# Output adds split in two and a bias split moved on chip, in a fused state-space and mixture-of-experts kernel

**Profiler page.** The page is one execution under the profiler, slowest core; times in us unless marked ns, Lnnn a source line. Parts: engine busy times, 40 slices in busy tenths (PEclk is TensorE's granted clock), DMA queues, the critical chain, the costliest instruction groups (busy, mean ns, idle before and its releaser), DMA issues.

```text
span 3705.7 us, 61710 instructions
## 1 busy us (share of the span) xinstructions
PE 3108.7 (84%) x16292; PEld 2058.0 (56%) x16292; DVE 3599.6 (97%) x2155; ACT 2596.6 (70%) x4949; POOL 3254.2 (88%) x1331
## 2 busy tenths in 40 slices
PE   7776888888888888888888888888888888888887
PEld 4354555555555555555555555555555555555554
DVE  6787999999999999999999999999999999999998
ACT  3345777777777777777777777777777777777776
POOL 0017999999999999999999999999999999999997
PEclk9888999999999999999999999999999999999999
DMA  9975556655656556555666555565656555565656
GB/s 323 347 134 158 164 156 174 183 136 157 173 175 184 162 157 173 160 154 165 172 180 183 161 164 157 158 172 164 172 164 183 172 162 140 173 174 162 174 162 175
DMA packets 332283, 644.66 MB, mean 174 GB/s; under 512 B 49510, under 2 KB 204157, under 8 KB 331712
## 3 DMA queue, kind: packets, MB, share of 16 engines
q1 hardware_dynamic: 252304, 538.77, 45.5%
q0 software_dynamic: 54560, 85.27, 12.9%
q10 hardware_dynamic: 25104, 16.91, 2.0%
HBM read 515.57 MB, written 142.82 MB: 178 GB/s over the span
## 4 chain that ended last, share of the span: by engine, by line
issue 34%; DVE 25%; PE 13%; POOL 10%; ACT 5%; DMA 4%; DVEq 1%; ACTq 1%; POOLq 0%; SPq 0%
DVE h L1293 18%; DVE hc L1281 7%; PE bank L665 7%; POOL u L1084 6%; PE bank L656 3%; ACT bank L825 2%; DMA dtx<-dtx_rows 2%; PE bank L613 2%; POOL xg L1026 1%; POOL out_rows L1038 1%; ACT ht L868 1%; DMA out_rows<-o_sb,sidx 1%; PE bank L507 1%; POOL dt_n L1004 1%; DMA out_rows<-y_sb 1%
## 5 line engine op out<-in xcount | busy, mean ns | idle before, releaser
L1084 POOL TENSOR_TENSOR u<-dtx,b_sb 128x2048 f32<-128x2048 f32 x512 | 2427.3, 4741 | 19.8 <-DMA dtx<-dtx_rows 13.3
L1293 DVE TENSOR_TENSOR_SCAN h<-bank,u 128x1024 f32<-128x1024 f32 x1024 | 2286.1, 2270 | 17.6 <-POOL u L1084 17.3
L825 ACT ACTIVATE bank<-dt,a_neg 128x1024 f32<-128x1024 f32 x1026 | 1134.6, 1108 | 396.7 <-DVE h L1293 379.8
L656 PE MATMUL bank<-xgt,w_sb 128*128 128x256 f32 x4096 | 1009.1, 389 | 217.5 <-ACT ht L868 212.4
L1281 DVE TENSOR_TENSOR hc<-h,bank 128x2048 f32<-128x2048 f32 x514 | 1160.7, 2258 | 2.4 <-ACT bank L900 1.7
L656 PEld LDWEIGHTS bank<-xgt,w_sb 128*128 128x128 f32 x4096 | 738.0, 190 | 562.7 <-issue 482.5
L665 PE MATMUL bank<-w_sb,ht 128*128 128x256 f32 x4096 | 972.7, 392 | 49.6 <-ACT o_sb L887 49.6
L665 PEld LDWEIGHTS bank<-w_sb,ht 128*128 128x128 f32 x4096 | 789.1, 197 | 252.4 <-issue 148.3
L868 ACT ACTIVATE ht<-bank,b_sb 128x256 f32<-128x256 f32 x1024 | 424.1, 464 | 291.4 <-PE bank L656 291.4
L613 PE MATMUL bank<-hc,rsum 128*32 128x512 f32 x4112 | 547.6, 605 | 1.2 <-DVE hc L1281 1.2
L1038 POOL DMA_INDIRECT out_rows<-o_sb,sidx x258 | 415.2, 1609 | 52.0 <-issue 35.3
(11 more groups left out here) (125 smaller groups left out, 1831.8 us busy)
## 6 DMA issues: line engine op xcount, KB each, us to landing
b_sb<-bc_rows SPq DMA_DIRECT2D x258, 512.0 KB, 4.3
c_sb<-bc_rows SPq DMA_DIRECT2D x258, 512.0 KB
dt<-dt_rows SPq DMA_DIRECT2D x132, 512.0 KB, 6.5
dtx<-dtx_rows SPq DMA_DIRECT2D x132, 512.0 KB, 7.0
w_sb<-w SPq DMA_DIRECT2D x18, 1024.0 KB, 5.5
dt_rows<-dt_n SPq DMA_DIRECT2D x137, 128.0 KB, 3.9
dtx_rows<-dtx_n SPq DMA_DIRECT2D x137, 128.0 KB
dt<-x SPq DMA_DIRECT2D x33, 512.0 KB, 8.7
```

The costliest lines, as they stand in the source:

```text
L656: mm = pe.matmul(m_ps[:, c, :], w1_sb[:, kk, ch * P:(ch + 1) * P], xgt[:, kk, :], start=(kk == 0), stop=(kk == KD - 1))
L825: act.activation(a_ps[k % 2], dt[:, k % GPP, :], ACT.Exp, scale=a_neg[:, col:col + 1]).then_inc(a_ready, 1)
L1084: pool.tensor_tensor(u[:, gp:gp + 2, :], dtx[:, gp:gp + 2, :], b_sb[:, j, :].unsqueeze(1).to_broadcast([P, 2, S]), ALU.mult).then_inc(u_re ...
L1293: dve.tensor_tensor_scan(h[:, k, :], a_ps[k % 2], u[:, k % UB, :], 0.0, ALU.mult, ALU.add).then_inc(scan_done, 1)
```

**Old kernel.**

- time, median of 3 runs: 3707.43 us (3707.28 to 3709.37)
- profiled execution: 3707.43 us, span 3705.7 us
- busy: VectorE (DVE): 3599.6 us, 97%
- busy: GpSimd (POOL): 3254.2 us, 88% (95% to 96% from 500 us on)
- busy: TensorE (PE): 3108.7 us, 84%
- busy: ScalarE (ACT): 2596.6 us, 70%
- granted TensorE clock, mean: 0.979
- DMA, first 50 us: 16 engines 94% busy, 293 GB/s
- 400 to 3690 us: VectorE waiting for u of GpSimd: 5.3 us, 10 times, longest 0.9 us
- 400 to 3690 us: GpSimd's product waiting for dtx rows: 12.7 us

**Computes.**

```python
def step(h, inp):
    x_t, dt_t, b_t, c_t = inp
    A_bar = jnp.exp(A[None] * dt_t[..., None])
    h = A_bar * h + (dt_t * x_t)[..., None] * b_t[:, None, :]
    y = jnp.einsum('bdn,bn->bd', h, c_t) + D_skip * x_t
...
h = jax.nn.relu(jnp.einsum('ecd,edh->ech', disp, w1) + b1[:, None, :])
out = jnp.einsum('ech,ehd->ecd', h, w2) + b2[:, None, :]
gathered = out[idx_k, loc_c]
y = jnp.einsum('tk,tkd->td', gates_k * valid, gathered)
...
x = L0_attn_x
xn = _layernorm(x, axis=-1)
x = x + _L0_attn_ref(xn, ...) + _L0_ffn_ref(xn, ...)
```

**Patch.** b2 now comes by a broadcast DMA into 65 partitions of the buffer of w2, GpSimd splits it there in wide operations that use the idle tile ht, and one-row copies put the three parts into rows 0, 32 and 64 of b2_parts, whose other rows are zero; the DRAM tensor and its DMAs are gone, and the first load of w2 waits for the split. The output add is made in two halves, in the second and third step of each sequence: each takes one half of y_sb in tiles of 128 tokens, so that its rows in DRAM are 1 KB long instead of 4 KB, and the transposes of y read contiguous columns.

```diff
--- before.py
+++ after.py
@@ -62,7 +62,6 @@
     xnt_d = nc.dram_tensor("xn_transposed", [KD, P, T], F32, kind="Internal").ap()
     bc_d = nc.dram_tensor("bc_rows", [4 * 2 * N, S], F32, kind="Internal").ap()
     dt_d = nc.dram_tensor("dt_rows", [2 * D, S], F32, kind="Internal").ap()
-    b2_d = nc.dram_tensor("b2_rows", [3, E * D], BF16, kind="Internal").ap()
     dtx_d = nc.dram_tensor("dtx_rows", [2 * D, S], F32, kind="Internal").ap()
 
     def groups(a):
@@ -98,10 +97,9 @@
         bcw = sb("bcw", [P, KD, 2 * N])
         bcb = sb("bcb", [2 * N, 1])
         b1_sb = sb("b1_sb", [P, (E + 1) * HC])
-        b2_parts = sb("b2_parts", [3, (E + 1) * D], BF16)
-        ones_h = sb("ones_h", [3, P], BF16)
-        b2_rest = sb("b2_rest", [P, E * D // P])
-        b2_cut = sb("b2_cut", [P, 3, E * D // P], BF16)
+        BR = 65
+        b2_parts = sb("b2_parts", [BR, (E + 1) * D], BF16)
+        ones_h = sb("ones_h", [BR, P], BF16)
         w1_sb = sb("w1_sb", [P, KD, H])
         w2_sb = sb("w2_sb", [P, HC, D])
 
@@ -163,6 +161,8 @@
         xgt = sb("xgt", [P, KD, SL])
         ht = sb("ht", [P, HC, SL])
         o_sb = sb("o_sb", [P, 2, SJ, D])
+        b2_rest = w2_sb[0:BR].rearrange("p c d -> p (c d)")
+        b2_high, b2_mid = (ht[0:BR, i * HC // 2:(i + 1) * HC // 2, :].bitcast(BF16).rearrange("p c s -> p (c s)") for i in range(2))
 
 
         y_ps = bank[:, 0:2, :]
@@ -180,8 +180,6 @@
         consts_in = sem("consts_in")
         weights_in = sem("weights_in")
         b2_split = sem("b2_split")
-        b2_out = sem("b2_out")
-        b2_in = sem("b2_in")
         bc_filled = sem("bc_filled")
         x_in = [sem(f"x_in{i}") for i in range(U)]
         stats_done = sem("stats_done")
@@ -300,7 +298,7 @@
             for dst, src in ((a_neg[:], log_a), (dtw[:], dt_wt.rearrange("(k p) e -> p k e", p=P)), (dtb[:], dt_b),
                              (bcw[:], bc_wt.rearrange("(k p) e -> p k e", p=P)), (bcb[:], bc_b),
                              (b1_sb[:, 0:E * HC], b1_t), (b1_sb[:, E * HC:(E + 1) * HC], b1_t[:, 0:HC]),
-                             (b2_rest[:], b2.rearrange("(p c) -> p c", p=P))):
+                             (b2_rest, b2.partition_broadcast(BR))):
                 sp.dma_start(dst, src).then_inc(weights_in, 16)
 
 
@@ -381,6 +379,7 @@
                 sp.dma_start(outf[i * rows:(i + 1) * rows].rearrange("(p r) d -> p (r d)", p=P),
                              xf[i * rows:(i + 1) * rows].rearrange("(p r) d -> p (r d)", p=P)).then_inc(base_out, 16)
             load_w1(0)
+            sp.wait_ge(b2_split, 8)
             load_w2(0)
             with sp.Fori(0, NG) as q:
                 sp.wait_ge(bcv_done, q + 1)
@@ -583,8 +582,7 @@
 
 
             pe.wait_ge(map_cleared, 1)
-            pe.wait_ge(b2_in, 16 * 2)
-            pe.wait_ge(b2_split, 1)
+            pe.wait_ge(b2_split, 8)
             pe.wait_ge(weights_in, 16 * 8)
             pe.wait_ge(xnt_in, 32)
             with pe.Fori(0, NG) as q:
@@ -616,8 +614,7 @@
 
             def turn_y(th):
                 for tb in range(TB):
-                    mm = turn(y_ps[:, th, tb * P:(tb + 1) * P],
-                              y_t[:, th, :].rearrange("c (p j) -> c j p", j=TB)[:, tb, :], True)
+                    mm = turn(y_ps[:, th, tb * P:(tb + 1) * P], y_t[:, th, tb * P:(tb + 1) * P], True)
                 mm.then_inc(yt_turned, 1)
 
             def add_skip(par, gh, th):
@@ -947,7 +944,7 @@
                             up_out(2)
                             if ng == 0:
                                 if gh == 1:
-                                    act.wait_ge(y_out, 16 * (b + 1))
+                                    act.wait_ge(y_out, 16 * 2 * (b + 1))
                                 y_up(0, 1 - gh, 2 * hf + 1)
                             lay_gather()
                         if k == 4:
@@ -970,7 +967,7 @@
                             lay_scatter()
             act.wait_ge(hc_done, 4 * STEPS + 2)
             act.activation(c_ps, c_sb[:, 1, HALF:S], ACT.Copy).then_inc(c_ready, 1)
-            act.wait_ge(y_out, 16 * B)
+            act.wait_ge(y_out, 16 * 2 * B)
             for th in range(2):
                 y_down(th, 4 * STEPS + th + 1 + NSUM0)
                 y_up(th, 1, 2 * 2 * B + th + 1)
@@ -982,18 +979,20 @@
             pool.memset(o_sb[:], 0.0).then_inc(zeroed, 1)
             pool.memset(y_sb[:], 0.0).then_inc(zeroed, 1)
 
+            pool.memset(b2_parts[:], 0.0)
             pool.memset(ones_h[:], 1.0).then_inc(b2_split, 1)
             pool.wait_ge(weights_in, 16 * 8)
-            for r in range(3):
-                pool.tensor_copy(b2_cut[:, r, :], b2_rest[:]).then_inc(b2_split, 1)
-                pool.wait_ge(b2_split, 2 * r + 2)
-                if r < 2:
-                    pool.tensor_tensor(b2_rest[:], b2_rest[:], b2_cut[:, r, :], ALU.subtract).then_inc(b2_split, 1)
-                    pool.wait_ge(b2_split, 2 * r + 3)
-            pool.dma_start(b2_d.rearrange("r (p c) -> p r c", p=P), b2_cut[:]).then_inc(b2_out, 16)
-            pool.wait_ge(b2_out, 16)
-            pool.dma_start(b2_parts[:, 0:E * D], b2_d).then_inc(b2_in, 16)
-            pool.dma_start(b2_parts[:, E * D:(E + 1) * D], b2_d[:, 0:D]).then_inc(b2_in, 16)
+            pool.tensor_copy(b2_high, b2_rest).then_inc(b2_split, 1)
+            pool.wait_ge(b2_split, 2)
+            pool.tensor_tensor(b2_rest, b2_rest, b2_high, ALU.subtract).then_inc(b2_split, 1)
+            pool.wait_ge(b2_split, 3)
+            pool.tensor_copy(b2_mid, b2_rest).then_inc(b2_split, 1)
+            pool.wait_ge(b2_split, 4)
+            pool.tensor_tensor(b2_rest, b2_rest, b2_mid, ALU.subtract).then_inc(b2_split, 1)
+            pool.wait_ge(b2_split, 5)
+            for part, (row, src) in enumerate(((0, b2_high), (32, b2_mid), (64, b2_rest))):
+                pool.tensor_copy(b2_parts[row:row + 1, 0:E * D], src[row:row + 1, :])
+                pool.tensor_copy(b2_parts[row:row + 1, E * D:(E + 1) * D], src[row:row + 1, 0:D]).then_inc(b2_split, 1)
 
             def dt_sum(p, buf):
 
@@ -1038,13 +1037,10 @@
                 pool.indirect_dma_start(outf, rows, o_sb[:, buf, j, :], None, bounds_check=T - 1, oob_is_err=False,
                                         compute_op=ALU.add).then_inc(o_scattered, 16)
 
-            out_y = outf.rearrange("(b h p j) d -> b p h (j d)", b=B, h=2, p=P)
-            y_rows = y_sb[:].rearrange("p (h j) d -> p h (j d)", h=2)
-
-            def add_y(seq, h0, h1):
-
-                pool.dma_start(out_y[bass.ds(seq, 1), :, h0:h1].rearrange("a p h x -> (a p) h x"),
-                               y_rows[:, h0:h1], accum_op=ALU.add).then_inc(y_out, 16)
+            def add_y(hf, th):
+
+                pool.dma_start(groups(outf)[bass.ds(hf, 1)].rearrange("a p j d -> (a p) j d"),
+                               y_sb[:, th * TB:(th + 1) * TB, :], accum_op=ALU.add).then_inc(y_out, 16)
 
             pool.wait_ge(gates_out, 16)
             pool.wait_ge(map_ready, 1)
@@ -1072,7 +1068,7 @@
                     st = b * SPS + s
                     gh, ng = s // HPB, s % HPB
                     hf = 2 * b + gh
-                    adds = gh == 0 and ng == 1
+                    adds = gh == 0 and ng in (1, 2)
                     for m in range(NPR):
                         j, gp = m // 2, 2 * (m % 2)
                         if gp == 0:
@@ -1084,10 +1080,10 @@
                         pool.tensor_tensor(u[:, gp:gp + 2, :], dtx[:, gp:gp + 2, :],
                                            b_sb[:, j, :].unsqueeze(1).to_broadcast([P, 2, S]), ALU.mult).then_inc(u_ready, 1)
                         if m == 0 and adds:
-                            pool.wait_ge(y_evac, 2 * hf + 3)
+                            pool.wait_ge(y_evac, 2 * hf + ng + 1)
                             pool.wait_ge(o_scattered, 16 * SJ * (st + 1))
                             settle(pool)
-                            add_y((b + B - 1) % B, 0, 2)
+                            add_y((hf + 2 * B - 2 + ng - 1) % (2 * B), ng - 1)
                         if m == 0:
                             gather(st + 1, (s + 1) % 2, 0)
                         if m == (1 if adds else 0):
@@ -1096,15 +1092,15 @@
                             dt_sum(NG + 1 + st, (s + 1) % 2)
                             dtx_part(NG + 1 + st, (b + 1 + (s + 1) // NG) % 2, (s + 1) % NG)
                         if m >= 2:
-                            scatter(st, (s + 1) % 2, m - 2, b + 1 if adds else None)
+                            scatter(st, (s + 1) % 2, m - 2, 2 * b + ng if adds else None)
 
             for j in range(SJ):
                 scatter(STEPS, 1, j, None)
             pool.wait_ge(o_scattered, 16 * SJ * (STEPS + 2))
             for th in range(2):
                 pool.wait_ge(y_evac, 2 * 2 * B + th + 2)
-                add_y(B - 1, th, th + 1)
-            pool.wait_ge(y_out, 16 * (B + 2))
+                add_y(2 * B - 2 + th, th)
+            pool.wait_ge(y_out, 16 * (2 * B + 2))
```

**Estimate beforehand.** GpSimd was taken to bound the loop, without slack against VectorE. The loop's 35 us, 1 to 2 us at the start and 2 us at the end made +38 us: 3745 us, range 3714 to 3768 us.

**Effect.** Run time went up by 0.95%.

The changed kernel took 3741.82 us (median of 4 runs, 3740.79 to 3744.49) beside 3707.36 us (median of 4) for the kernel before: 34.4 us more, a ratio of 1.0095 with a 95% interval of 1.0079 to 1.0111. The profiled execution (3743.84 us) has a span of 3742.1 us against 3705.7 us, 36.4 us more.

The account below looks back on a forecast made before the run.

Parts of the forecast that it names:

- GpSimd sets the loop's pace: Main loop: GpSimd needs 210.3 us a batch of eight steps, VectorE 209.9 us, so GpSimd has no slack left.
- A longer issue for more rows: Output adds in the loop: 512 rows take about 2.05 us to issue; with the second add, 2.9 us more a batch.
- Waits for dtx rows would shrink by 0.7 us a batch: Main loop: GpSimd's waits for fresh dtx rows, some 1.2 us a batch, absorb 0.7 us of the added issue time.
- The loop's term: Main loop: 2.9 us a batch for adds, less 0.7 us of waits, is 2.2 us times 16, 35 us.
- Two issues or more rows?: Output adds in the loop: the old add grows by 0.7 us, the new one costs 2.05 us plus a gap.
- The start, 1 to 2 us for a larger b2 load: Kernel start: b2 load grows from 8 KB to about 0.5 MB while DMA engines are full, 1 to 2 us.
- The end, 2 us: Kernel end: the last two output adds are issued 1.1 us slower each, 2 us.
- The rival of the forecast: Output adds: issue costs by bytes, two half-size adds cost hardly more, dtx waits absorb it; stays at 3710 us; same 0.08.

**Why the prediction was right in its time, and where its terms were off.**

The time was forecast as 3745 us and measured as 3741.82 us. The main cause was named and holds: GpSimd had no slack against VectorE in the loop, and the change gives it a second output add in each of the 16 sequences. Its terms were off in both directions, and the errors nearly cancel: that the time came out within 4 us is partly luck.

1. *GpSimd sets the loop's pace.* Right. The kernel before needed 210.44 us for a batch of eight steps (one sequence) where VectorE alone needs 8 x 26.24 = 209.9 us. The forecast had 210.3 us for GpSimd, but in it 1.2 us a batch for waits for fresh rows of dtx; the 12.7 us measured from 400 us on are 0.8 us a batch. With the loop part of the change alone (two adds, rows of 1 KB, contiguous transposes) put into the kernel before, it took 3737.99 us, 30.9 us more. In the whole change, cutting 0.5 us of GpSimd's work out of every step, with the adds untouched, gave back 20.4 us, and a batch fell from 212.20 to 210.69 us. VectorE waited 24.4 us for GpSimd's products from 400 us on, 5.3 us before, while its own pace (two scans and one product in 6.56 us) stayed as it was.

2. *A longer issue for more rows.* The mechanism exists, the size was wrong, and this is the term that was mis-sized most. I drew a line through two sizes (0.94 us for 128 rows, 1.31 us for 256) and read off 2.05 us for 512. Measured are 1.48 us in the median and 1.52 us in the mean, against 1.31 and 1.39 us for the one add before. The line doesn't hold, and it mixed two sizes of row: medians were 0.99 us for 128 rows of 4 KB, 1.31 us for 256 of 4 KB, 1.40 to 1.48 us for 512 of 1 KB and 1.67 us for 1024 of 1 KB. At equal bytes four times the rows cost 0.4 to 0.5 us. The gather behind an add starts 0.31 us after it, and 0.16 us after the product where there is no add, so an add costs 0.15 us beside its own time. The change then adds 2 x (1.52 + 0.15) - (1.39 + 0.15) = 1.8 us a batch, not the 2.9 us of the forecast.

3. *Waits for dtx rows would shrink by 0.7 us a batch.* They did not: from 400 us on GpSimd waited 12.7 us for them before and 16.4 us after. The loop's term was 2.2 us a batch, 35 us, in the forecast and 1.76 us a batch, 28 us, as measured: 1.1 us too much for the issues, and 0.7 us taken off for waits that did not shrink.

4. *Two issues or more rows?* The forecast let both count, and both do. Two adds with the old rows of 4 KB, with the number of DMA packets nearly unchanged, cost 16.3 us. Cutting their rows to 1 KB, together with the contiguous transposes, cost another 14.6 us, and the longer issues make 13 us of that. One add with rows of 1 KB cost 15.6 us, of which a third is the longer issue and the rest a wait of GpSimd ahead of it, 10.8 us in all, that the profile doesn't name and that the changed kernel has for 0.7 us only. So the packets as such, moving in the DMA engines, are not needed to explain the loop; GpSimd's time is. The contiguous transposes were not tried alone; a transpose of y on TensorE took 273 ns in the median with them and 284 ns without, so nothing speaks for a cost.

5. *The start, 1 to 2 us for a larger b2 load.* Wrong in cause and size. The delay was 8.1 us in the changed kernel, and with the b2 part alone 9.9 us of the time. With the same load and GpSimd's split left out it was 0 us (ratio 0.9998, interval 0.9989 to 1.0008). The forecast put the split "where GpSimd is idle" and didn't ask what VectorE does there: four TENSOR_SCALARs of the normalisation took 9.93 us instead of 1.38 us while GpSimd ran its operations on 65x2048 elements, and the next four 3.31 us, 10.5 us lost in all. Nothing moved in the DMA engines from 25 to 30 us, and they were 94% busy in the first 50 us of the kernel before. That such a prologue can't make up what they lost is my reading; the runs show the two ends, the blocked operations and the late start. TensorE's granted clock of 0.50 from 30 to 35 us (1.00 before), behind 5 us without work, may have a share in it that no run separates. The Trainium skill, "SBUF — State Buffer", section "Who interferes with whom", says that tensor_scalar can take a pair of ports that VectorE shares with GpSimd, and that the one which issues first holds it for its whole instruction. The trace agrees: TENSOR_SCALARs were held up, the longest for 4.21 us where the operation of GpSimd beside it took 4.05 us, while four BATCH_NORM_STATS2 took 1.39 us beside copies of GpSimd, as without them (1.40 us).

6. *The end, 2 us.* Too much. The two last issues took 2.72 us against 1.88 us, and the stretch from the last copy into y_sb to the end grew by 0.5 us.

The sum as measured in the traces: 8.1 + 27.8 + 0.5 = 36.4 us of span, against 1.5 + 35 + 2 in the forecast.

The main cause of the 34.4 us is thus that GpSimd, on which VectorE already had to wait, issues a second and longer output add in each sequence (28 us in the loop); the other 8 us are GpSimd's split of b2, which blocked VectorE at the start. The rival of the forecast, that two adds of half the size cost hardly more than one, falls with the two adds of 4 KB rows: 16.3 us. A loss by time in the DMA engines is not excluded in every microsecond, but the issue times account for the loop: 1.8 us a batch of added issue time, 1.76 us measured. The order of adds and scatters, which semaphores keep, costs next to nothing: from 400 us on GpSimd waited 2.5 us ahead of all output adds, 2.2 us before.

**What to carry to other kernels.**

When two engines run level, look at what each waits for and at the lengths of single steps, not at busy shares or at the shares of the chain that ended last. GpSimd was 88% and VectorE 97% busy both before and after, and the chain went 31% through GpSimd and 1% through VectorE in a kernel that was as fast as the one before, with 10% and 25%. A microsecond more on the engine that feeds a short ring of buffers is paid almost in full in the step where it falls (1.8 us a batch added, 1.76 us paid); slack in other steps helps only as far ahead as the ring lets that engine run. "The engine is idle there" is half of a check; ask also whether its operations block an engine that is not idle, and look for instructions that are many times as long as their kind.

**What the runs showed of the hardware that I had not expected.**

- GpSimd operations on SBUF held up VectorE's TENSOR_SCALAR 128x256 from 0.41 us to a mean of 1.7 us (8 of them from 16 to 36 us), and such a stretch counts as busy in the profile: 5.00 us of 5.00 us with two instructions.
- A cast on GpSimd from f32 to bf16 took 1.89 us for 1x2048 and 1.89 us for 65x2048: the number of partitions didn't matter.
- An accumulating DMA of 1024 rows left GpSimd idle for up to 2.0 us before its issue, in 11 cases from 400 us on. With 512 rows there were 2 cases of up to 0.5 us in one kernel and 6 of up to 1.0 us in another, and with 256 rows of 4 KB 2 to 5 cases of up to 0.7 us.
- The Trainium skill, "DMA: Bandwidth & Descriptors", section "Anatomy of one DMA — SWDGE (gpsimd) path", says that many descriptors can be emitted before their added cost shows. The runs agree in part: GpSimd's issue grew with the number of rows, but slowly, from 0.99 us for 128 rows of 4 KB to 1.67 us for 1024 of 1 KB.
